# The edge stage of a two-layer graph network: GpSimd issues each group's scatters ahead of its gathers

## The diff under test

In GpSimd's loop the scatters of group n-3 are issued ahead of the gathers of group n, where they were issued behind them. Instructions, buffers and semaphores are otherwise those of before. For the first three groups there is nothing to scatter.

```diff
                 def body(i, q, pair):
                     for p in range(R):
                         n = i * R + p + 1
-                        gather(i, p, n)
                         if not (first(i) and p < AH):
                             scatter((p - AH) % R, n - AH)
+                        gather(i, p, n)
                     if not (isinstance(i, int) and i < FETCH):
                         fetch_behind(i, q)
```

## What the kernel has to compute

```python
src_vec = concat([x[node_i], time_features])
tgt_vec = concat([x[node_j], edge_features, edge_time])
q = relu(src_vec @ Wq + bq)          # 2 heads of 64
k = relu(tgt_vec @ Wk + bk)
v = tgt_vec @ Wv + bv
att = sum(q * k, per head) * SCALE
e = exp(att - segment_max(att, node_i)[node_i])
scores = e / segment_sum(e, node_i)[node_i]
out_emb = segment_sum(scores * v, node_i)
h = relu(concat([out_emb, x]) @ W1 + b1) @ W2 + b2
```

## Baseline

| what | value |
|---|---|
| time, median of 3 | 4359.38 us (4357.99 to 4362.45) |
| profiled execution | 4357.38 us, span 4355.7 us |
| VectorE busy in the span | 3185.6 us (73%) |
| GpSimd busy in the span | 2510.7 us (58%) |
| gathers of the stage (L1640), 784 | 753.8 us, mean 961 ns |
| scatters of the stage (L1647), 784 | 776.4 us, mean 990 ns |
| VectorE's addition (L1833), 196 | 239.0 us; idle before it 559.2 us, 434.2 us of it until gathered rows |
| 2800 to 3400 us, within the stage | busy: PE 451.80, DVE 425.95, ACT 348.80, POOL 457.10 us |
| 3840 to 3890 us, end of the stage | busy: PE 0.00, DVE 45.26, ACT 0.70, POOL 6.76 us |

### One profiled run, no edit

How to read it: one execution, slowest core, us unless ns; L and a number is a source line. 1 busy time by engine, 2 the same in 40 slices (tenths; PEclk the granted TensorE clock), 3 DMA queues, 4 the chain that set the end, 5 groups by cost and what they waited for, 6 DMA issues and landing times. The chain is left out here.

```text
span 4355.7 us, 77403 instructions
## 1 busy us (share of the span) xinstructions
PE 3377.0 (78%) x15511; PEld 2282.3 (52%) x15511; DVE 3185.6 (73%) x7739; ACT 2215.2 (51%) x6682; POOL 2510.7 (58%) x2708
## 2 busy tenths in 40 slices
PE   5887888886979995776777777777777767729995
PEld 4666666664459993454445444444544545414443
DVE  5888888887865555466767667676776767689995
ACT  2666666665745553245656555555655656510002
POOL 4777777774011114677777777777777777731110
PEclk8888888887989997788888888888888888869997
DMA  6777777775944544678788788778878777757772
GB/s 208 196 194 199 196 198 197 197 196 172 332 148 146 147 130 135 200 236 246 238 249 242 244 252 239 247 234 250 249 238 251 240 246 241 237 204 308 300 304 72
DMA packets 530539, 953.74 MB, mean 219 GB/s; under 512 B 130321, under 2 KB 327954, under 8 KB 517394
## 3 DMA queue, kind: packets, MB, share of 16 engines
q0 software_dynamic: 115040, 475.92, 35.0%
q1 hardware_dynamic: 338258, 362.52, 29.5%
q10 hardware_dynamic: 77184, 114.72, 7.3%
HBM read 772.44 MB, written 180.39 MB: 219 GB/s over the span
## 5 line engine op out<-in xcount | busy, mean ns | idle before, releaser
L1713 PE MATMUL edgeso_ps<-edgeso_win,edgeso_pick 128*128 128x384 f32 (+2 forms) x2352 | 730.2, 475 | 498.2 <-DVE edgeso_msg L1835 497.6
L1647 POOL DMA_INDIRECT msg_s<-edgeso_msg,edgeso_to x784 | 776.4, 990 | 244.6 <-issue 228.2
L682 POOL DMA_INDIRECT firsto_gs<-ta,firsto_idx x784 | 740.7, 945 | 286.2 <-issue 226.5
L1640 POOL DMA_INDIRECT edgeso_rows<-tn,edgeso_idx x784 | 753.8, 961 | 247.0 <-issue 235.3
L1713 PEld LDWEIGHTS edgeso_ps<-edgeso_win,edgeso_pick 128*128 128x128 f32 x2352 | 481.3, 243 | 686.0 <-issue 613.9
L1907 ACT ACTIVATE edgeso_ftr<-edgeso_ps 128x128 f32<-128x128 f32 (+1 forms) x1176 | 295.6, 295 | 926.9 <-PE edgeso_ps L1713 896.3
L1890 ACT ACTIVATE edgeso_run<-edgeso_run,edgeso_weight 128x64 f32<-128x64 f32 x2944 | 722.8, 334 | 1.5
L1833 DVE TENSOR_TENSOR edgeso_fs<-edgeso_ps,edgeso_rows 128x1024 f32<-128x1024 f32 x196 | 239.0, 1219 | 559.2 <-DMA edgeso_rows<-tn,edgeso_idx 434.2
L1730 PE MATMUL edgeso_ps<-edgeso_we,edgeso_fe 128*128 128x256 f32 (+1 forms) x1960 | 554.7, 381 | 0.0
L2274 PE MATMUL softs_ps<-softs_prod,ident 128*128 128x512 f32 x800 | 351.8, 600 | 71.8 <-DVE softs_prod L2247 71.7
L1726 PE MATMUL edgeso_ps<-edgeso_wt,edgeso_ft 64*128 64x128 f32 x1568 | 386.8, 327 | 19.7 <-DMA edgeso_win<-tn 19.5
(11 more groups left out here) (265 smaller groups left out, 5964.0 us busy)
## 6 DMA issues: line engine op xcount, KB each, us to landing
shared<-edgeso_msg ACTq DMA_DIRECT2D x196, 260.0 KB, 8.1
firsto_keyrow<-rowf SPq DMA_DIRECT2D x196, 256.0 KB
shared<-firsto_h ACTq DMA_DIRECT2D x196, 256.0 KB
second_h<-shared SPq DMA_DIRECT2D x98, 512.0 KB, 4.8
thirdo_h<-shared SPq DMA_DIRECT2D x196, 256.0 KB, 2.6
edgeso_fe<-in_fe SPq DMA_DIRECT2D x196, 256.0 KB
edgeso_win<-tn SPq DMA_DIRECT2D x196, 192.0 KB
firsto_target<-rowf SPq DMA_DIRECT2D x196, 128.0 KB
```

Source lines behind the costliest of these rows:

```text
L682: g.indirect_dma_start(gs[k][:, c, :], None, d.ta, bass.IndirectOffsetOnAxis(ap=idx[k][:, c:c + 1], axis=0)).then_inc(got[k], 16)
L1640: g.indirect_dma_start(rows[p][:, c, :], None, d.tn, bass.IndirectOffsetOnAxis(ap=idx[p][:, c:c + 1], axis=0)).then_inc(got[p], 16)
L1647: g.indirect_dma_start(d.msg_of[0], bass.IndirectOffsetOnAxis(ap=to[p][:, c:c + 1], axis=0), msg[0][p][:, c, :], None).then_inc(put[p], 16)
L1713: last = nc.tensor.matmul(ps[p % 2][:, c, a * D:b * D], pick[p][:, c * P:(c + 1) * P], win[p][:, a * D:b * D], start=False, stop=True, ski ...
```

## Measured

Change in run time: +0.49%.

| what | before | after |
|---|---|---|
| time, median | 4359.38 us (4357.99 to 4362.45) | 4379.47 us (4378.91 to 4384.37, 5 runs) |
| ratio, 95% interval | | 1.0049 [1.0036, 1.0063], slower by 20.1 us in the medians |
| profiled execution | 4357.38 us, span 4355.7 us | 4384.37 us, span 4382.7 us |
| first to end of last gather of the stage | 2051.6 us | 2073.8 us |

The profiled execution after is 4.9 us above its median. Its stage begins 4.5 us later than in the profiled execution before (first gather at 1771.88 us against 1767.37), though up to there the two kernels are the same.

The account below looks back on a forecast made before the run. The prediction took GpSimd's issuing of indirect transfers to bound the second layer's edge stage. To 4359.4 us it added 5.0 us at the start, 5.1 at the end and 1 for waits: 4370.5 us, range 4363 to 4382.

Parts of the forecast that it names:

- The bound: Edge stage of the second layer: GpSimd's issuing of indirect transfers is the bound, 10.1 us per group of gathers and scatters.
- The ends: Stage's start: fourth group's gathers leave the first message's wait, +5.0 us; stage's end: last gathers one scatter block later, +5.1 us.
- The middle: Steady state: GpSimd stays gapless, the message path of 7.6 us fits in 10.1 us; 1 us in all for occasional waits.
- The strongest other way: VectorE's wait of some 9 us per four groups shrinks, hiding both ends: 4358 us; chance of within 0.2%: 0.26.
- The sum: Whole kernel: 4359.4 + 5.0 + 5.1 + 1 = 4370.5 us; slower by over 0.2% given 0.70.

## Looking back

### Why the prediction was right on the bound and the ends, and wrong on the middle

The change cost 20.1 us, 4359.4 to 4379.5 us, ratio 1.0049 [1.0036, 1.0063]. **The main cause: GpSimd's queue of indirect transfers bounds the edge stage without a gap, and putting a group's scatters ahead of the next gathers shortens by one block the distance between what VectorE makes and where GpSimd needs it. This costs two blocks of work that no longer hide at the stage's ends, and short waits in the middle.** With the old distance restored (scatters first, but of the group four back) and the fetch's address written a turn earlier, the kernel took 4358.3 us, the time of before (ratio 0.9995 [0.9986, 1.0004]).

The time lies inside the stated range of 4363 to 4382 us, but no term of the forecast's sum accounts for the range's upper 11 us. That the measured time, 9 us above the sum, still fell inside it is in part luck: the term that was missed happened to be smaller than that margin.

- **The bound: right.** The forecast was that GpSimd has no spare time in the stage. In the trace before, every gap between its transfers in the middle is 0.3 us, and a trip of four groups takes 42.2 us. In the trace after, the stretch from the first scatter to the last gather is 21.6 us longer: 10.1 us of blocks that moved in and 12.8 us of short waits on GpSimd, less 1.4 us by which the transfers were shorter. A variant of the changed order with the run fetch put behind the scatters instead of ahead of them waited 2.8 us in each of 46 trips, 114 us above the usual gap, and its kernel took 4476.9 us, 117 us above before, the two blocks at the ends included. The Trainium skill, "DMA: Bandwidth & Descriptors", section "SWDGE vs HWDGE vs iDMA", says that transfers issued from GpSimd, direct and indirect, have their descriptors written by software on its cores. The trace agrees as far as it goes: each one holds the engine for 0.95 to 1.0 us, before and after alike; what the engine does in that time it doesn't show.

- **The ends: right, perhaps a little large.** Forecast: 5.0 us at the start, as the fourth group's gathers leave the wait for the first message, and 5.1 us at the end, as the last gathers come one scatter block later. In the trace the wait at the start grew from 6.1 to 12.4 us while the first scatter came at the same place (27.9 us after the first gather, 27.4 before), and the last gather moved back by both blocks. With the order of before restored at the two ends alone the kernel took 4371.4 us, 8.0 us less than the changed one. It is less than 10.1, but the runs, with an interval of some 5 us to each side, don't tell 8 from 10, and that variant shows a wait of 1.9 us of its own at the start. The forecast also let the last addition follow the last gather's end by 2.75 us; in the trace after it was 5.1 us. The variant with the time of before has 5.2 us there, so no cost is shown for it.

- **The middle: wrong, the step that failed.** The prediction had GpSimd stay gapless in the steady state and gave 1 us for all waits. They are near 13 us in the trace: 6.1 us ahead of scatters and 6.7 us ahead of fetches, over the usual gap. Two things were missed.
  - *The fetch has an input of its own.* It needs an address that VectorE writes at the end of its third turn of a trip. The prediction followed the message and not this. Between the third turn's end and the fetch stood one gather block and one scatter block; in the new order that scatter block comes behind the fetch. Before, the address was a median of 4.2 us ahead of the fetch, and the new order takes 5.1 us. VectorE makes good 1.7 us of that, as it adds the third group's rows 3.3 us after their last gather's end and not 5.0 us. So the median lead after is 0.8 us, just the 0.82 us that the hand-over takes, and in 13 trips the fetch waits. With the address written a turn earlier, and nothing else, these waits were gone and the kernel took 4373.1 us, 6.3 us less.
  - *The distance for messages was worked out for the ordinary group.* The rows of a trip's fourth group land some 3 us after the last gather's end, those of the first group, behind the run fetch, 5.1 us after it in the new order. Taken with 4.3 us of work and a hand-over of 0.83 us that makes 10.2 us, where the two blocks in between and the usual gap give 10.4 us. That is the median. In the trace after, the fourth group's scatter waited in just the 13 trips of the middle whose rows came 5.4 to 6.2 us after the gather's end, and in none of the 33 with 5.3 us or less. The prediction took 7.6 us for its sum and left the hand-over without a number, though it said that the turn behind the fetch has less room. With the ends restored and the address early, 4366.1 us and 4 us above before remained, with message waits of 5.6 us in its trace.

- **The strongest other way: did not come.** It was that VectorE's wait of some 9 us per trip for the rows behind the fetch would shrink and hide the ends. It shrank, from a mean of 8.8 to 6.7 us, but the idle time came back within the same trip: the waits before the third and fourth groups' additions grew from 2.1 to 4.4 us. A trip still takes GpSimd's 42 us. The first group's rows come 2.3 us later after the fetch (medians 16.2 and 13.9 us), though their gathers are issued 5.1 us later. This cost nothing either, as the variant with the time of before has it too.

- **The sum.** 10.1 us for the ends and 1 us for waits gave 4370.5 us. Measured by taking parts away: 8.0 us ends, 6.3 us address, and about 4 to 6 us messages, for 20.1 us in all. The sign held, and the term for the ends about; the waits of the middle, forecast at 1 us, cost about as much as the ends.

What isn't settled is the exact split of the last 4 us: the profiled executions of two variants with the same order in the middle differ by 4 us in their message waits (1.3 and 5.6 us).

### What to carry to other kernels

Where an in-order queue is the bound and has no gaps, a reordering of it has nothing to gain in the middle, only at the ends; ask of each entry how far its inputs are ahead (its slack), and subtract the move from each. Do it for every input, also that of a small entry once per trip, and for the group with the longest path rather than for the ordinary one, with the hand-over as a term. At the ends count which blocks used to lie inside a wait: a rotation of the same sequence moves whole blocks out of it.

### What the runs showed of the hardware that was not expected

- From the end of VectorE's instruction to the start of the GpSimd transfer that waited for it are 0.82 and 0.83 us (address and message, in the trace after), the longer part of a wait that reads 1.14 us. An input that is ready 0.8 us ahead is only just in time.
- Rows gathered right behind the run fetch, which brings 32 rows of 520 bytes to each of 128 partitions (2.1 MB), were added by VectorE 7.8 us after the last gather's end (median before), those of a trip's fourth group after 3.5 us. With four scatters between fetch and gathers it was 5.1 us for the first. By the Trainium skill, "DMA: Bandwidth & Descriptors", section "Anatomy of one DMA — SWDGE (gpsimd) path", a transfer costs 2.0 us plus its bytes over 436 GB/s; an estimate from that page for a gather of 128 rows of 1,544 bytes is 2.5 us. The trace shows 3.5 us and 7.8 us up to the start of the consumer, both longer; it doesn't show how much of that is the queue and how much the load, and the measured values decide here.
- With one scatter block between fetch and gathers instead of none the message path behind the fetch gets looser, not tighter: the same short distance between gathers and scatters cost 117 us without it and 20 us with it, since the first group's gathers then start 5.1 us later but their rows land only 2.3 us later.
